# Front of a mixture-of-experts block reordered, with two experts instead of three converted there, and the final combination spread evenly

### Which function is being tuned?

```python
x = x + jnp.tanh(g_xattn[0]) * _L0_xattn_ref(_layernorm(x, axis=-1), ctx_1024, ctx_1024, Wq, bq, Wk, bk, Wv, bv, Wo, bo, 8)
x = x + jnp.tanh(g_ffn[0]) * _L0_ffn_ref(_layernorm(x, axis=-1), centroids, routing_bias, Wfc_r, Wproj_r, Wfc_sh, Wproj_sh)

# _L0_xattn_ref
q_fft = jnp.fft.rfft(q, axis=-1)
k_fft = jnp.fft.rfft(k, axis=-1)
corr = jnp.fft.irfft(q_fft * jnp.conj(k_fft), n=L, axis=-1)
top_k = int(1 * math.log(L))
mean_value = corr.mean(axis=(1, 2))
_, index = jax.lax.top_k(mean_value.mean(axis=0), top_k)
weights = mean_value[:, index]
tmp_corr = jax.nn.softmax(weights, axis=-1)
for i in range(top_k):
    rolled = jnp.take(v, (pos + index[i]) % L, axis=-1)
    agg = agg + rolled * tmp_corr[:, i][:, None, None, None]
out = agg.transpose(0, 3, 1, 2).reshape(B, L, D)
return out @ Wo.T + bo

# _L0_ffn_ref
raw = jnp.einsum('bsd,ed->bse', x, centroids)
balanced = jax.nn.sigmoid(raw + routing_bias)
_, top_idx = jax.lax.top_k(balanced, TOP_K)
h_sh = jax.nn.gelu(jnp.einsum('bsd,nfd->bsnf', x, Wfc_sh), approximate=False)
shared_out = jnp.einsum('bsnf,ndf->bsd', h_sh, Wproj_sh)
h_r = jax.nn.gelu(jnp.einsum('bsd,efd->bsef', x, Wfc_r), approximate=False)
expert_out = jnp.einsum('bsef,edf->bsed', h_r, Wproj_r)
routed_out = jnp.einsum('bsed,bse->bsd', expert_out, combine)
return x + shared_out + routed_out
```

### Which lines change?

The row blocks are loaded ahead of the context blocks, and VectorE begins with them; the bias copies come later. The key bias, the value weight product and its bias (outproducts) follow the last band product, and ScalarE takes two of the copies from PSUM over. GpSimd normalises with a multiply and an add instead of a subtract and a multiply. All loads of weight pieces beyond the first eight are queued behind the bands, and the conversions come later in the streams. Sixteen pieces (two experts) are converted in the front instead of 24, and the other eight in the shared units. The first value job stands between the third and the fourth skewed sum. In the shared units the routing steps and the first turns stand one or two units earlier. In the last units the combinations are spread as 1, then 2 a unit, then 4, and the last store is cut in two.

```diff
--- before.py
+++ after.py
@@ -60,17 +60,17 @@
 
 WORDER = [0, NE + 1, 1, 2, 3, 4, 5, 6, 7, 8]
 PIECES_ALL = len(WORDER) * NPIECE
-FRONT = 3 * NPIECE
+FRONT = 2 * NPIECE
 RING = 8
 SHORT = 4
 RING_END = 8 * NPIECE
 
 
-PIECES = [0] * 4 + [1] * 7 + [0] * 8 + [2] * 20 + [1] + [1] * 8
+PIECES = [0] * 3 + [1] * 7 + [0] * 2 + [1] * 5 + [2] * 22 + [0] + [1] * 8
 assert len(PIECES) == UNITS_A and sum(PIECES) == PIECES_ALL - FRONT
 
 
-COMBINES = [0] * 3 + [3, 2] * 6 + [2]
+COMBINES = [0] + [2] * 14 + [4]
 assert len(COMBINES) == UNITS_C and sum(COMBINES) == 2 * NT
 
 
@@ -146,7 +146,7 @@
 
         xtf = xt[:, :, :, :].rearrange("p a k t -> p (a k t)").bitcast(F32)
         wsrc = xtf[:, 0:4 * KD * D].rearrange("p (w k d) -> p w k d", w=4, k=KD)
-        stage_xt = xtf[:, 0:SHORT * PIECE].rearrange("p (a c) -> p a c", c=PIECE)
+        stage_r0 = region(0)[:, 0:SHORT * PIECE].rearrange("p (a c) -> p a c", c=PIECE)
         wq, wk, wv, wo = (wsrc[:, i] for i in range(4))
         rows = xtf[0:B, 4 * KD * D:4 * KD * D + 2048].rearrange("p (a j) -> p a j", j=512)
         tot, rep, pen, cm = (rows[:, i] for i in range(4))
@@ -246,7 +246,7 @@
             q = slot_of(p)
             if q < SHORT:
                 return stage[:, q, :]
-            return stage_xt[:, q - SHORT, :] if p < FRONT else stage_r6[:, q - SHORT, :]
+            return stage_r0[:, q - SHORT, :] if p < FRONT else stage_r6[:, q - SHORT, :]
 
         def landed(p):
 
@@ -320,13 +320,24 @@
 
             weight(1, "Wk", s.w_in)
             weight(0, "Wq", s.w_in)
-            for b in range(B):
-                cr = A["ctxT"].rearrange("(k p) t -> p k t", p=P)
+            cr = A["ctxT"].rearrange("(k p) t -> p k t", p=P)
+
+            def context(b):
                 sp.dma_start(ctxt[:, :, b * L:(b + 1) * L], cr[:, :, b * L:(b + 1) * L]).then_inc(ctx_in[b], 16)
+
+            def rows_in(b):
                 sp.dma_start(xres[:, b * TB:(b + 1) * TB, :], xr[:, b * TB:(b + 1) * TB, :]).then_inc(xin[b], 16)
-                if b == 0:
-                    weight(2, "Wv", s.w2_in)
-                    weight(3, "WoT", s.w2_in)
+
+            rows_in(0)
+            context(0)
+            rows_in(1)
+            context(1)
+            rows_in(2)
+            context(2)
+            weight(2, "Wv", s.w2_in)
+            weight(3, "WoT", s.w2_in)
+            rows_in(3)
+            context(3)
 
             def piece(p):
                 if p >= RING_END + SHORT:
@@ -335,10 +346,7 @@
                     sp.wait_ge(s.piece_low, p - RING + 1)
                 sp.dma_start(stage_of(p), A["W"][WORDER[p // NPIECE] * NPIECE + p % NPIECE]).then_inc(piece_in[slot_of(p)], 16)
 
-            for p in range(SHORT):
-                piece(p)
-            sp.wait_ge(s.ubias_done, 1)
-            for p in range(SHORT, RING):
+            for p in range(RING):
                 piece(p)
 
             for b in range(B):
@@ -347,8 +355,8 @@
                 sp.wait_ge(band_out[b], 16)
                 skew = bass.AP(band_d.tensor, band_d.offset + b * SKEW, [[B * SKEW + 1, P], [1, L]])
                 sp.dma_start(gsk[:, b, :], skew).then_inc(skew_in[b], 16)
-                for p in range(RING + 4 * b, RING + 4 * (b + 1)):
-                    piece(p)
+            for p in range(RING, FRONT):
+                piece(p)
 
             sp.wait_ge(s.crow_ready, 2)
             sp.dma_start(crow_d[:, 0:SKEW - 1], crow[:, 0:SKEW - 1]).then_inc(s.crow_out, 16)
@@ -372,11 +380,18 @@
                 store(i, j)
             routed_tiles(sp, sbody)
 
-            for b, done in ((2, combined(2 * TB - 1)), (3, combined(4 * TB - 1)), (0, combined(6 * TB - 1)), (1, added(UNITS_A + UNITS_C - 1))):
+            def out(n, to, done):
                 sp.wait_ge(s.acc_done, CR + done)
                 o = A["out"].rearrange("(n p) d -> p n d", p=P)
-                sp.dma_start(o[:, b * TB:(b + 1) * TB, :], xres[:, b * TB:(b + 1) * TB, :]).then_inc(s.out_done, 16)
-            sp.wait_ge(s.out_done, 16 * B)
+                sp.dma_start(o[:, n:to, :], xres[:, n:to, :]).then_inc(s.out_done, 16)
+
+            end = added(UNITS_A + UNITS_C - 1)
+            out(2 * TB, 3 * TB, combined(2 * TB - 1))
+            out(3 * TB, 4 * TB, combined(4 * TB - 1))
+            out(0, TB, combined(6 * TB - 1))
+            out(TB, TB + 2, end - 1)
+            out(TB + 2, 2 * TB, end)
+            sp.wait_ge(s.out_done, 16 * (B + 1))
 
         @block.gpsimd
         def _(pool):
@@ -421,13 +436,20 @@
                     plink(pool.tensor_scalar(z, z, -0.5, 1.5, ALU.mult, ALU.add))
                     plink(pool.tensor_tensor(y, y, z, ALU.mult))
 
+            def shifts(b):
+
+                t = slice(b * TB, (b + 1) * TB)
+                plink(pool.tensor_tensor(rstd[:, t, 3], mv[:, t, 0], rstd[:, t, 2], ALU.mult))
+                plink(pool.tensor_scalar(rstd[:, t, 3], rstd[:, t, 3], -1.0, None, ALU.mult))
+
             def normalised(b):
 
                 newton(b, b - 1)
+                shifts(b)
                 if b >= 2:
                     pool.wait_ge(s.xnt_done, KD * (b - 1))
                 for n in range(b * TB, (b + 1) * TB):
-                    pool.tensor_scalar(xn[:, n % (2 * TB), :], xres[:, n, :], mv[:, n, 0:1], rstd[:, n, 2:3], ALU.subtract, ALU.mult).then_inc(s.xn_ready, 1)
+                    pool.tensor_scalar(xn[:, n % (2 * TB), :], xres[:, n, :], rstd[:, n, 2:3], rstd[:, n, 3:4], ALU.mult, ALU.add).then_inc(s.xn_ready, 1)
 
             def store(b):
                 pool.dma_start(yn_d.rearrange("(n p) d -> p n d", p=P)[:, b * TB:(b + 1) * TB, :],
@@ -436,9 +458,7 @@
             def normalise(b):
 
                 newton(b, B + b - 2)
-                t = slice(b * TB, (b + 1) * TB)
-                plink(pool.tensor_tensor(rstd[:, t, 3], mv[:, t, 0], rstd[:, t, 2], ALU.mult))
-                plink(pool.tensor_scalar(rstd[:, t, 3], rstd[:, t, 3], -1.0, None, ALU.mult))
+                shifts(b)
                 if b > 1:
                     pool.wait_ge(s.xt_done, 2 * (b - 1))
                     pool.wait_ge(yn_out[b % 2], 16 * (b // 2))
@@ -509,11 +529,15 @@
             pe.wait_ge(s.b_in, 16 * 3)
             for c in range(KD):
                 for o in range(KD):
-                    mm(ps[:, 2, c:c + 1], wq[:, o, c * P:(c + 1) * P], bkT[:, o:o + 1], start=(o == 0), stop=(o == KD - 1))
-            for c in range(KD):
-                for o in range(KD):
-                    last = mm(ps[:, 2, 2 + c:3 + c], wk[:, o, c * P:(c + 1) * P], bqT[:, o:o + 1], start=(o == 0), stop=(o == KD - 1))
-            last.then_inc(s.vec_done, 1)
+                    last = mm(ps[:, 2, c:c + 1], wq[:, o, c * P:(c + 1) * P], bkT[:, o:o + 1], start=(o == 0), stop=(o == KD - 1))
+            last.then_inc(s.zbias_done, 1)
+
+            def keybias():
+
+                for c in range(KD):
+                    for o in range(KD):
+                        last = mm(ps[:, 1, c:c + 1], wk[:, o, c * P:(c + 1) * P], bqT[:, o:o + 1], start=(o == 0), stop=(o == KD - 1))
+                last.then_inc(s.v1_done, 1)
 
             def outproducts():
 
@@ -521,13 +545,13 @@
                 for c in range(KD):
                     for o in range(KD):
                         last = mm(ps[:, 6, c * D:(c + 1) * D], wv[:, o, c * P:(c + 1) * P], wo[:, o, :], start=(o == 0), stop=(o == KD - 1))
-                last.then_inc(s.prod_done, 1)
+                last.then_inc(s.wvo_done, 1)
                 pe.wait_ge(s.bvb_ready, 1)
                 for o in range(KD):
                     last = mm(ps[:, 7, 0:D], bvb[:, o, :], wo[:, o, :], start=(o == 0), stop=(o == KD - 1))
                 last.then_inc(s.ubias_done, 1)
 
-            pe.wait_ge(s.prod_taken, 1)
+            pe.wait_ge(s.wkq_ready, 1)
             def zjob(q):
                 b, j = q // 2, q % 2
                 if j == 0:
@@ -558,7 +582,7 @@
                 pe.wait_ge(s.xnt_taken, 4 * (b + 1))
                 pe.wait_ge(s.xnt_more, 4 * (b + 1))
                 if b < 2:
-                    pe.wait_ge(s.prod_taken, 4)
+                    pe.wait_ge(s.zbias_ready, 1)
                 else:
                     pe.wait_ge(s.band_taken, 3 * (b - 1))
                 for h in range(2):
@@ -573,6 +597,9 @@
 
                 if q < 4:
                     pe.wait_ge(s.z_taken, 4 * B)
+                    pe.wait_ge(s.wvo_ready, 1)
+                    if q >= 2:
+                        pe.wait_ge(s.ubias_ready, 1)
                 else:
                     pe.wait_ge(s.u_taken, 2 * (q // 2 - 1))
                 for h in range(2):
@@ -585,28 +612,31 @@
             for b in range(B):
                 zjob(2 * b)
                 zjob(2 * b + 1)
-                if b == 0:
-                    outproducts()
                 xntjob(2 * b)
                 xntjob(2 * b + 1)
                 if b:
                     bandjob(b - 1)
             bandjob(B - 1)
 
-            ujob(0)
-            ujob(1)
-
+            keybias()
```

(157 more changed lines are left out.)

### What does the profiler show before the change?

How to read it: one execution, slowest core, us unless ns; L and a number is a source line. 1 busy time by engine, 2 the same in 40 slices (tenths; PEclk the granted TensorE clock), 3 DMA queues, 4 the chain that set the end, 5 groups by cost and what they waited for, 6 DMA issues and landing times.

```text
span 540.0 us, 10922 instructions
## 1 busy us (share of the span) xinstructions
PE 490.7 (91%) x3700; PEld 373.6 (69%) x3701; DVE 268.6 (50%) x598; ACT 262.4 (49%) x514; POOL 164.0 (30%) x256
## 2 busy tenths in 40 slices
PE   5988786799998999998999999999999998899892
PEld 5466373355765666666888898888888977776562
DVE  1876659756655897756333233322233222223754
ACT  0367233323742688874555555555455444445430
POOL 2484000157700277743111121111200101005772
PEclk9989997799998999999999999999999998999987
DMA  7916634111410077463011111111111121002444
GB/s 233 323 43 202 217 98 163 39 40 39 121 56 2 22 213 236 119 195 100 12 50 50 47 39 58 39 58 39 49 40 50 31 51 26 24 30 79 127 138 126
DMA packets 31787, 48.93 MB, mean 91 GB/s; under 512 B 5892, under 2 KB 16164, under 8 KB 31752
## 3 DMA queue, kind: packets, MB, share of 16 engines
q1 hardware_dynamic: 25016, 36.85, 21.3%
q0 software_dynamic: 5072, 11.47, 7.7%
q10 hardware_dynamic: 1664, 0.15, 0.2%
HBM read 37.79 MB, written 10.66 MB: 90 GB/s over the span
## 4 chain that ended last, share of the span: by engine, by line
PE 77%; DVE 9%; POOL 5%; DMA 3%; ACT 3%; issue 3%; SPq 0%; DVEq 0%; ACTq 0%; POOLq 0%
PE ps L766 20%; PE ps L783 19%; PE ps L685 15%; PE ps L705 12%; POOL wr L430 3%; PE ps L581 2%; DVE xres L1376 2%; PE ps L720 2%; DMA band_d<-wr 1%; DVE xres L1207 1%; PE ps L628 1%; ACT hs L930 1%; DVE wr L1110 1%; DVE stats L1040 1%; ACT ps L927 1%
## 5 line engine op out<-in xcount | busy, mean ns | idle before, releaser
L1236 DVE SCALAR_TENSOR_TENSOR hs<-ps,hs 128x512 f16<-128x512 f32 (+1 forms) x156 | 100.2, 642 | 220.7 <-ACT hs L930 220.6
L927 ACT ACTIVATE ps<-ps 128x512 f32<-128x512 f32 (+1 forms) x156 | 84.8, 544 | 125.8 <-PE ps L685 72.8
L766 PE MATMUL ps<-rt,wr 128*128 128x256 f16 (+1 forms) x1104 | 123.0, 259 | 7.1 <-DVE hs L1236 3.9
L930 ACT ACTIVATE hs<-ps 128x512 f16<-128x512 f32 (+1 forms) x156 | 87.1, 559 | 63.9 <-PE ps L783 61.8
L783 PE MATMUL ps<-wr,hs 128*128 x936 | 117.4, 274 | 0.1
L766 PEld LDWEIGHTS ps<-rt,wr 128*128 x1104 | 98.5, 98 | 22.7 <-issue 11.1
L783 PEld LDWEIGHTS ps<-wr,hs 128*128 128x128 f16 x936 | 89.5, 98 | 11.7 <-issue 0.2
L489 POOL DMA_INDIRECT rt<-yn_d,gidx x39 | 37.6, 963 | 185.6 <-PE ps L720 177.9
L685 PE MATMUL ps<-xt,wr 128*128 128x512 f16 x192 | 49.3, 398 | 1.8 <-DVE xt L1230 1.8
L477 POOL DMA_INDIRECT tok_d<-tok,place x32 | 36.2, 1130 | 48.0 <-DVE place L1333 38.6
L705 PE MATMUL ps<-ws,hs 128*128 128x256 f16 x384 | 47.2, 275 | 2.3 <-DVE xres L1376 2.3
(11 more groups left out here) (225 smaller groups left out, 457.8 us busy)
## 6 DMA issues: line engine op xcount, KB each, us to landing
stage<-in_W SPq DMA_DIRECT2D x48, 256.0 KB, 3.2
wr<-in_W SPq DMA_DIRECT2D x20, 256.0 KB, 3.3
yslot_d<-stage SPq DMA_DIRECT2D x16, 256.0 KB, 2.1
xt<-in_W SPq DMA_DIRECT2D x12, 256.0 KB, 3.5
wr<-in_ctxT SPq DMA_DIRECT2D x4, 512.0 KB, 10.1
xres<-in_x SPq DMA_DIRECT2D x4, 512.0 KB, 10.1
yn_d<-wr POOLq DMA_DIRECT2D x4, 512.0 KB, 3.6
out_y<-xres SPq DMA_DIRECT2D x4, 512.0 KB, 3.4
```

Source lines behind the costliest of these rows:

```text
L766: last = mm(ps[:, n % RH, f * cols:(f + 1) * cols], wtile(w, a, k, (FU * g + f) * P, P), xst[:, j % RR, c, k, 0:cols], start=(m == 0), sto ...
L927: act.activation(ps[:, n % RH, 0:cols], ps[:, n % RH, 0:cols], ACT.Gelu, scale=1.0 / (SC * SC)).then_inc(s.g_ready, 1)
L930: act.activation(hs[:, n % RH, 0, 0:cols], ps[:, n % RH, 0:cols], ACT.Copy, scale=SC).then_inc(s.hi_done, 1)
L1236: v.scalar_tensor_tensor(out=hs[:, n % RH, 1, 0:cols], in0=ps[:, n % RH, 0:cols], scalar=SC, in1=hs[:, n % RH, 0, 0:cols], op0=ALU.mult, o ...
```

### What were the times without the change?

| | us |
|---|---|
| time, median of 3 runs | 543.16 (542.12 to 544.4) |
| time of the profiled execution | 541.76 |
| its span | 540.0 |
| TensorE busy | 490.7 (91%) |
| VectorE busy | 268.6 (50%) |
| ScalarE busy | 262.4 (49%) |
| GpSimd busy | 164.0 (30%) |

### Faster or slower?

Run time went down by 3.3%.

| | before | after |
|---|---|---|
| time, median, us | 542.77 (542.12 to 544.4) | 525.08 (524.64 to 525.34) |
| span of the profiled execution, us | 540.0 | 523.2 |
| TensorE / VectorE / ScalarE / GpSimd busy, us | 490.7 / 268.6 / 262.4 / 164.0 | 483.7 / 267.6 / 263.3 / 155.1 |
| mean granted clock | 0.966 | 0.983 |

The ratio of the times is 0.9669, 95% interval 0.9645 to 0.9692: 3.3% faster, some 18 us. The median of before comes from four runs here, the fourth taken beside those of after.

A forecast was written before the change was run, and what follows sets the result against it. It took a chain, not an engine's total, to bound the kernel up to the first mixing product, and TensorE the shared units. Gains of 12.4 + 3.8 + 0.5 = 16.7 us gave 526.5 us, range 519 to 534.

The forecast's parts named there:

- GpSimd's form of the normalisation: Front, before the first mixing product: multiply and add takes 599 ns a tile against 1336, saving about 2.9 us a block.
- The last band product 5.5 us earlier: Front: value products and key bias leave TensorE's stream, so the product beginning at 48.5 us should end about 5.5 us earlier.
- The disturbed band store: Front: last store took 5.3 us behind four weight pieces; with those behind the bands it should take 2.2 us.
- The moved work fills the wait: Front: value products, key bias, three sums and first value job fill the wait; last sum near 56 us, not 68.
- Four conversions instead of eight ahead of the circulants: Front: conversions take 2.7 us instead of 4.8, so circulants start near 73.5 us, not 86.0.
- its 12.4 us: Front: the gain by the start of the circulants, entered unchanged in the sum of 16.7 us.
- The shared units about even: Shared units: still bound by TensorE; eight more conversions fit beside them, with routing stalls about even.
- The strongest counter-case: Shared units: conversions and earlier routing delay activation splits, TensorE stalls and clocks lower, losing 20 us: 546 us; slower 0.03.
- The tail: Last units: spread combinations remove 3.4 us before the last additions, halved last store some 0.4, expert change about 0.5.
- 0.5 us at the change of expert: Last units: the expert change gives about 0.5 us, a separate term of the sum.
- The halved last store: End of the kernel: cutting the last store in two gives some 0.4 us.

### Why was the prediction right in its sum and wrong in two of its steps?

It gave 526.5 us, between 519 and 534; the kernel took 525.08. The main cause of the gain is that the front was one chain of waits, and that two of its links were cut. With only GpSimd's multiply and add and the later loading of the last eight front pieces, the old kernel took 532.2 us, ratio 0.9814 (0.9784 to 0.9843): 10 of the 18 us.

**GpSimd's form of the normalisation: right.** The prediction read 1336 against 599 ns for one 128x256 tile from two lines of the same page. After the change the operation took 558 ns. In the old kernel this alone was worth 4.0 us of span (5.6 us by the ratio of the times, 0.9896), and put back in the new one it cost 3.9 us of span. Along with the two operations, the edit changes the tile of the first scalar, and no run tells these apart. The Trainium skill, "GPSIMD Engine Reference", section 4.1 Engine selection, calls one-input elementwise work on GpSimd roughly line-rate against VectorE. VectorE took 408 ns for a subtract and multiply on such a tile and 410 for a multiply and add. So the trace agrees roughly for GpSimd's multiply and add, at 1.4 times that, and not for its subtract and multiply, at 1222 ns in the run that put it back.

**The last band product 5.5 us earlier: wrong, it was 9.4, and luck kept the sum right.** The row that it named as the last band product, at 48.5 us, was the third; the fourth followed and ended at 55.4. The chain of waits shows only one group of 16 matmuls there, as from it the chain goes on to the third band's store; the timeline shows 32 matmuls in a row. The third product was read as ending at 52.0 us and as the last; 5.5 us off that gives 46.5, and the fourth did end at 45.97. So two errors cancelled: a starting point 3.4 us too early and a gain 3.9 us too small. Taken off the true end of 55.4, the 5.5 us would have given 49.9, and the rest of the sum, which builds on it, by an estimate a time some 3.4 us longer. The runs show about half of the 9.4: GpSimd's form was worth 4.4 us at this place in the old kernel and 4.65 in the new. The other half (rows loaded first, bias and value weight products moved away) was not run alone. A count of instructions in a row (64 for four bands, so 16 a band) would have told it.

**The disturbed band store: right in kind.** The store took 5.33 us among four weight pieces and 2.2 us alone. Delaying the pieces alone made the old kernel 6.4 us faster (0.9882, 0.9851 to 0.9914). Of that, 4.4 us lie between the fourth band and the last sum: TensorE's idle 3.4 us, and the matmuls behind it, which took 1.92 us instead of 0.98.

**The moved work fills the wait: right.** The prediction put the end of the last sum near 56 us, and it came at 56.1 (by the luck above). Key bias, value products, three sums and the first value job now run back to back from 45.97 us on. The gain from fourth band to last sum is for that reason only 2.4 us, though the store's disturbance was worth 4.4: the work that moved there takes time too.

**Four conversions instead of eight ahead of the circulants: right.** The circulants began at 72.9 us, predicted 73.5. With the last four also moved away, the stretch from the last sum to the circulants shrank by another 2.5 us, so each conversion there costs its length up to the circulants. By the first up product 1.2 to 1.7 us of it were left. The prediction carried its 12.4 us unchanged from there to the end; 1.1 us were lost at once, since the first mixing products took 6.34 us at a granted clock of 0.58, in place of 5.21 us at 0.71; in both kernels TensorE had waited for the circulants just before.

**The shared units about even: right.** 48 units and the routed tiles took 382.9 us before and 381.9 after, although eight more conversions ran among them. The strongest counter-case, 20 us of stalls there, did not come.

**The tail: near in total, wrong in its terms.** It gave the tail 4.3 us, and 3.9 were measured. It said that the spread of the combinations removes the 3.4 us between the last down product and the last additions, and gives 0.5 us at the change of expert. That gap only fell to 2.6 us, and the 16 units themselves became 2.6 us shorter. The step that failed is that the gathers would be done in time. GpSimd issues 32 gathers one after another, each 0.95 us busy with 0.30 us behind it. From the first to the last issue it took 43.5 us before and 39.7 us after, and the last landed 2.7 us later before and 3.1 us after. Before, GpSimd waited 7.0 us in all for VectorE to free a buffer, after 0.9: the new spread took those waits away, and what is left is the issue rate itself (31 steps of 1.28 us). With the old spread put back alone the stage took 48.6 us in place of 45.8, while its matmuls ran at full clock in 43.8; so of the 3.4 us that the stage gained, 2.7 are the gathers. The lower clock in the old kernel's last units (0.96) made its matmuls 2.0 us longer but stood for at most the other 0.7, since the rest was hidden behind the gathers. The halved last store was predicted to give 0.4 us; the additions and the store at the end took 0.5 us less, which no run tested alone. The Trainium skill, "DMA: Bandwidth & Descriptors", section Anatomy of one DMA — SWDGE (gpsimd) path, puts about 2.0 us of fixed time on such a transfer and calls the generation of descriptors small and variable. An estimate from its formula for these gathers of 128 KB is 2.3 us; the trace has a median of 2.8 us to landing, which is near. But what bounds this stage is 0.95 us of GpSimd for each gather and 0.30 us behind it, and here the measurement decides.

Left open: the earlier loading of the rows, the moved bias and value products and the earlier routing steps were not run alone. In the trace the first statistics begin at 8.18 us in place of 12.56. Against the old kernel with both the multiply and add and the later loads, the whole change starts the circulants 2.6 us earlier. Of these, 2.1 us are gained by the end of the last sum and lie where the front was reordered, and 0.5 behind it, where four fewer conversions (2.4 us) pay for a seventh value job (1.8 us more of TensorE).

### What carries over to other kernels?

Where several engines hand small blocks to each other, follow the chain by its last block, and count the instructions of a group against the number of blocks before calling a row the last. Keep bulk loads out of the DMA queue while a short round trip through DRAM is on the path, and put work that nobody waits for yet into the wait: the idle time costs once by itself and again in the matmuls behind it (here 3.4 us, then 0.9). A tail with many indirect gathers has a floor, the number of gathers times the issue interval of GpSimd; compare it with the matmuls' time before spreading anything.

### What did the runs show of the hardware?

- GpSimd's fused operation with two scalars from SBUF took 1222 to 1336 ns as subtract and multiply (scalars from two tiles), and 558 to 599 ns as multiply and add (scalars from one tile), on the same 128x256 float32 shape. VectorE took 408 and 410 ns for these two forms.
- GpSimd issued indirect gathers of 128 KB at one per 1.25 us when it waited for nothing else: 0.95 us busy and 0.30 us behind. Landing took a median of 2.8 us.
- A 320 KB store to DRAM took 5.33 and 5.59 us behind four 256 KB loads of the same queue, and 2.16 us with these loads behind it.
- Transposes behind 3.2 us of TensorE idle time took 1.97 us for 8 instructions, and 1.09 us behind 1.1 us of idle time; the two sum matmuls took 1.92 us behind 3.4 us idle, and 0.98 without. The view by stretches puts the granted clock of the last 16 units at 0.96 before and 1.00 after.
- A lower clock in a stage can cost much less than it adds to the matmuls: with the old spread of the combinations and the matmuls of the last units 2.0 us faster, the wait from the last down product to the last additions grew from 3.4 to 4.7 us, and the stage was 0.7 us shorter.
